# Idle matmuls at start and end, TensorE's update ahead of the fold, and the last batch summed on VectorE

**Profiler page.** How to read it: one execution, slowest core, us unless ns; L and a number is a source line. 1 busy time by engine, 2 the same in 40 slices (tenths; PEclk the granted TensorE clock), 3 DMA queues, 4 the chain that set the end, 5 groups by cost and what they waited for, 6 DMA issues and landing times.

```text
span 753.7 us, 17661 instructions
## 1 busy us (share of the span) xinstructions
PE 652.2 (87%) x4392; PEld 385.5 (51%) x4392; DVE 628.6 (83%) x2592; ACT 394.8 (52%) x873; POOL 330.4 (44%) x379
## 2 busy tenths in 40 slices
PE   1674995677999999999999999999999999999975
PEld 0553663344555555555555555555555555555432
DVE  5998888778889888888888888888888888888763
ACT  6963993022555555555555555555555555555553
POOL 2000006622355555555555555555555555555464
PEclk9999995699999999999999999999999999999988
DMA  7100000103443444434444444444444444442333
GB/s 231 57 0 1 0 0 1 35 29 85 114 93 93 91 91 91 91 91 91 91 91 92 91 91 92 104 98 99 102 98 99 98 98 106 97 96 66 64 66 77
DMA packets 61292, 60.37 MB, mean 80 GB/s; under 512 B 21796, under 2 KB 56724, under 8 KB 60756
## 3 DMA queue, kind: packets, MB, share of 16 engines
q1 hardware_dynamic: 58836, 59.34, 34.5%
q10 hardware_dynamic: 2240, 0.73, 0.4%
q0 software_dynamic: 192, 0.01, 0.0%
HBM read 55.18 MB, written 4.89 MB: 80 GB/s over the span
## 4 chain that ended last, share of the span: by engine, by line
PE 45%; DMA 15%; DVE 15%; issue 10%; POOL 7%; ACT 5%; POOLq 0%; ACTq 0%; DVEq 0%; SPq 0%
PE bank L1310 16%; PE bank L1415 7%; DMA skill_rows<-w_d 6%; DMA feat_parts<-w_d 6%; DVE feat_parts L932 5%; PE bank L1405 4%; PE bank L1406 4%; PE bank L1322 3%; DMA w_d<-wT 3%; POOL feat_parts L439 2%; ACT skill_rows L580 2%; PE bank L1173 2%; PE bank L1211 2%; PE bank L1222 1%; PE bank L1202 1%
## 5 line engine op out<-in xcount | busy, mean ns | idle before, releaser
L580 ACT ACTIVATE skill_rows<-bank,b1T,w_scale 128x512 f32<-128x512 f32 x256 | 198.0, 777 | 80.1 <-PE bank L1406 76.9
L1310 PE MATMUL bank<-feat_parts 128*128 128x256 f32 (+3 forms) x512 | 163.2, 444 | 15.0 <-DVE feat_parts L932 13.1
L1415 PE MATMUL bank<-skill_rows,w_sb 128*64 128x256 f32 x1024 | 122.5, 382 | 0.0
L1310 PEld LDWEIGHTS bank<-feat_parts 128*128 128x128 f32 x512 | 90.1, 192 | 60.6 <-issue 19.1
L418 POOL TENSOR_TENSOR t_z<-t_z,power 128x4 f32<-128x4 f32 x32 | 32.5, 1017 | 176.3 <-DVE t_z L979 176.3
L553 ACT ACTIVATE feat_parts<-bank 128x384 f32<-128x384 f32 (+2 forms) x96 | 36.5, 380 | 114.9 <-DVE feat_parts L938 114.2
L1415 PEld LDWEIGHTS bank<-skill_rows,w_sb 128*64 128x64 f32 x1024 | 71.2, 138 | 35.8 <-ACT skill_rows L580 2.7
L439 POOL TENSOR_TENSOR feat_parts<-skill_rows 128x512 f32<-128x512 f32 x64 | 81.4, 1271 | 13.9 <-DVE skill_rows L1067 13.9
L932 DVE TENSOR_TENSOR_SCAN feat_parts<-same,feat_parts 128x512 f32<-128x512 f32 x62 | 86.9, 1441 | 0.0
L424 POOL TENSOR_TENSOR h_scale<-t_h,power 128x4 f32<-128x4 f32 x32 | 32.4, 1012 | 98.0 <-DVE t_h L1010 98.0
L1067 DVE SCALAR_TENSOR_TENSOR skill_rows<-bank,b2T,feat_parts 128x256 f32<-128x256 f32 x128 | 52.9, 472 | 12.4 <-PE bank L1415 12.4
(11 more groups left out here) (259 smaller groups left out, 1233.7 us busy)
## 6 DMA issues: line engine op xcount, KB each, us to landing
skill_rows<-w_d SPq DMA_DIRECT2D x32, 512.0 KB, 6.2
feat_parts<-w_d SPq DMA_DIRECT2D x32, 512.0 KB, 6.2
same<-factor_d SPq DMA_DIRECT2D x31, 512.0 KB, 3.9
skill_rows<-skill_row_d SPq DMA_DIRECT2D x4, 1024.0 KB, 7.8
out<-o_sb SPq DMA_DIRECT2D x32, 128.0 KB, 5.9
w_sb<-in_L_ffn_W ACTq DMA_DIRECT2D x2, 256.0 KB
w_d<-wT SPq DMA_DIRECT2D x32, 16.0 KB, 1.4
table_k<-table_d SPq DMA_DIRECT2D x9, 2.5 KB
```

Of the source, the lines that this page charges most:

```text
L580: act.activation(hid[:, e, :], h_bank[e % 2][:, :], ACT.Gelu, bias=b1T[:, e:e + 1], scale=w1_scale[:, e:e + 1]).then_inc(ac_gelu, 1)
L1310: last = pe.matmul(n_bank[sc % 2][:, 0:WIDE[sc]], xs[:, k, sc * P:(sc + 1) * P], xs[:, k, sc * P:S], start=(k == 0), stop=(k == NK - 1))
L1415: last = pe.matmul(z_bank[q % 2][n * D:(n + 1) * D, at:at + S // 2], w2_sb[:, e, :], hid[:, e, n * (S // 2):(n + 1) * (S // 2)], start=Tru ...
```

**Old kernel.**

| what | value |
|---|---|
| median of 3 runs | 755.88 us (755.05 to 760.0) |
| the profiled execution, its own time and its span | 755.61 us, 753.7 us |
| busy: TensorE, VectorE, ScalarE, GpSimd | 652.2 us (87%), 628.6 us (83%), 394.8 us (52%), 330.4 us (44%) |
| granted TensorE clock, 115 to 140 us | 0.50 |
| granted TensorE clock, 145 to 710 us | 1.00 |
| granted TensorE clock, 720 to 730 us | 0.74 |
| granted TensorE clock, 740 to 754 us | 0.82 |
| TensorE busy in 400 to 500 us, VectorE busy there | 95.79 us, 88.09 us |
| one turn in the steady part (the same instruction at 395.85 and at 413.99 us) | 18.14 us |
| the two scans of a turn: at 154.32 us, beside no expert work | 2.33 us |
| the two scans of a turn: at 689.59 us, beside GpSimd's addition from 689.25 us | 3.14 us |
| GpSimd's last additions of a batch: halves, `both` | 1.27 us, 0.73 us |

**Task.**

```python
h = tok_ref(x, mask, ...)                  # running counts, then a linear encoding
# attention, a recurrence over the tokens of each sequence:
x_t    = 0.97 * x_state + relu(v_prev @ Dx.T)
x_t    = x_t / max(sum(abs(x_t)), 1e-12)
a_star = einsum('bdn,bn->bd', rho, x_t)
y_t    = relu(ln(a_star) @ Dy.T) * relu(x_t)
v_star = ln(y_t @ E.T)
rho    = 0.97 * rho + ln(v_prev)[:, :, None] * x_t[:, None, :]
h = h + v_star
# experts:
xn = layernorm(h) * gamma + beta
w  = softmax of the 2 largest of (xn @ Wr + br), spread over 8 experts
for e in range(8):
    y = y + (gelu(xn @ W1[e] + b1[e]) @ W2[e] + b2[e]) * w[..., e, None]
out = h + y
```

**Change tried.** TensorE runs idle matmuls (`keep_running`, 128x128 by 128x512 in bf16, into banks whose contents are not used) where it waited: 14 and 28 ahead of the factors, 8 ahead of the first turn, up to 11 in each of turns 0 to 2, 12 in turn B, and 5 ahead of the last fold. In every turn that looks ahead, `fold(i - 4)` comes behind `update(i + 1)` instead of ahead of it, and VectorE does the first half of the scan's input ahead of `finish`. In turns B + 1 and B + 2 the expert pairs are spread in another order, and the hidden products 5 and 7 come earlier. The last batch is summed on VectorE between its weightings, into `last_acc` and `last_both`, and GpSimd's additions for it are gone.

```diff
@@ vector
+            def scan_input(b, k):
+                if k == 0:
+                    dve.wait_ge(ld_factor, 16 * b)
+                dve.wait_ge(pe_pre, NK * b + k + 1)
+                dve.scalar_tensor_tensor(relu_b[:, k, :], n_bank[k][:, :], 0.0, factor[:, 1, :], ALU.max, ALU.mult)\
+                   .then_inc(dv_relu, 1)
             def scan(b):
-                dve.wait_ge(ld_factor, 16 * b)
                 wait(dve, pe_s, C * b)
                 wait(dve, dv_y, 2 * NK * b)
-                for k in range(NK):
-                    dve.wait_ge(pe_pre, NK * b + k + 1)
-                    dve.scalar_tensor_tensor(...)
                 for k in range(NK):
                     dve.wait_ge(dv_relu, NK * b + k + 1)
                     dve.tensor_tensor_scan(xs[:, k, :], factor[:, 0, :], relu_b[:, k, :], 0.0, ALU.mult, ALU.add)\
...
+            def last_sum(q):
+                dve.wait_ge(dv_tm, NP * (B - 1) + q + 1)
+                wait(dve, dv_sum, q - 1)
+                dve.tensor_tensor(last_acc, tm[:, 0, :] if q == 1 else last_acc, tm[:, q, :], ALU.add).then_inc(dv_sum, 1)
+            def last_halves():
+                dve.wait_ge(dv_sum, NP - 1)
+                dve.tensor_tensor(last_both, last_acc[:, 0:S // 2], last_acc[:, S // 2:S], ALU.add).then_inc(dv_sum, 1)
...
                     gate(i, 1)
+                if ahead:
+                    scan_input(i + 1, 0)
                 if done:
                     finish(i - 4)
                 if ahead:
+                    scan_input(i + 1, 1)
                     scan(i + 1)
...
@@ tensor
+            def keep_running(n, idle_bank):
+                for _ in range(n):
+                    pe.matmul(idle_bank[:, :], table_k[:, D:D + P], feat_k[:, 0:S], start=True, stop=True)
+            keep_running(14, bank[1])
             pe.wait_ge(upd_in, 1)
...
                 pe.wait_ge(first_set, 1)
+                keep_running(28, bank[7])
                 pe.wait_ge(factors_in, 1)
...
                     hidden(k, 3, 1 - side)
+                    if ending:
+                        expert_out(k, 0)
                     hidden(k, 4, 1 - side)
+                    if ending:
+                        hidden(k, 5, 1 - side)
+                filling = isinstance(i, int) and i < 3
+                if filling:
+                    keep_running(3, bank[2])
                 if att:
                     values(i)
+                if filling:
+                    keep_running(2, bank[2])
...
                 if rt:
+                    if isinstance(i, int) and i == B:
+                        keep_running(8, n_bank[0])
                     weights_T(t)
...
-                if done:
-                    fold(i - 4)
+                if filling and i < 2:
+                    keep_running(4, bank[2])
                 if isinstance(i, int) and i == 2:
                     expert_parts_T()
                 if ahead:
                     update(i + 1)
-                if mlp:
+                if ending:
+                    hidden(k, 7, 1 - side)
+                if done:
+                    if isinstance(i, int) and i == B:
+                        keep_running(4, n_bank[0])
+                    fold(i - 4)
+                if mlp and not ending:
                     hidden(k, 7, 1 - side)
...
+                if filling:
+                    keep_running(2, bank[6] if i == 2 else bank[2])
                 if att:
                     z_rows(i)
...
             expert_T()
+            keep_running(8, bank[2])
...
             turn(B + 2, False, False, False, True, True, False, 0)
+            keep_running(5, n_bank[0])
             fold(B - 1)
```

More of the change, by code:

```diff
@@ L195, in program @@
         both = sb("both", [P, S // 2])
+        last_acc, last_both = relu_b[:, 0, :], relu_b[:, 1, 0:S // 2]
         o_sb = sb("o_sb", [P, C, D])
@@ L236, in program @@
         dv_x, dv_diag, dv_y, dv_h = sem("dv_x"), sem("dv_diag"), sem("dv_y"), sem("dv_h")
-        dv_relu = sem("dv_relu")
+        dv_relu, dv_sum = sem("dv_relu"), sem("dv_sum")
         dv_gap, dv_w, dv_tm, dv_out, dv_lg = sem("dv_gap"), sem("dv_w"), sem("dv_tm"), sem("dv_out"), sem("dv_lg")
@@ L465, in turn @@
                     weighted_input(i + 1)
-                if mlp:
+                if mlp and (not isinstance(i, int) or i < B + 2):
                     add_pairs(i - 3, 0)
@@ L483, in _ @@
             turn(B + 2, False, False, False, True, True, False, 0)
-            add_pairs(B - 1, 1)
-            add_halves(B - 1)
-            add_experts(B - 1)
         @block.scalar
@@ L919, in first_scan @@
                        .then_inc(dv_x, 1)
+            def scan_input(b, k):
[4 more added lines that the diff above has]
+                   .then_inc(dv_relu, 1)
             def scan(b):
-                dve.wait_ge(ld_factor, 16 * b)
                 wait(dve, pe_s, C * b)
                 wait(dve, dv_y, 2 * NK * b)
-                for k in range(NK):
-                    dve.wait_ge(pe_pre, NK * b + k + 1)
-                    dve.scalar_tensor_tensor(relu_b[:, k, :], n_bank[k][:, :], 0.0, factor[:, 1, :], ALU.max, ALU.mult)\
-                       .then_inc(dv_relu, 1)
                 for k in range(NK):
@@ L1112, in turn @@
                     merge(t, m)
+                final = isinstance(i, int) and i == B + 2
                 if mlp:
@@ L1115, in turn @@
                     weigh(k, 1, 1 - side)
+                if final:
+                    last_sum(1)
                 if att:
@@ L1126, in turn @@
                     weigh(k, 2, 1 - side)
+                    if final:
+                        last_sum(2)
                     weigh(k, 3, 1 - side)
+                if final:
+                    last_sum(3)
+                    last_halves()
                 assert n.n in (0, N_RES) and m.n in (0, N_MLP), (n.n, m.n)
@@ L1425, in fold @@
             def fold(b):
-                pe.wait_ge(po_acc, b + 1)
+                total = both
+                if isinstance(b, int) and b == B - 1:
+                    pe.wait_ge(dv_sum, NP)
+                    total = last_both
+                else:
+                    pe.wait_ge(po_acc, b + 1)
                 if isinstance(b, int):
@@ L1433, in fold @@
                     y = ly[:, 256:512].rearrange("p (n c d) -> p c n d", n=2, c=2)[:, c]
-                    last = pe.transpose(y, both[:, c * P:(c + 1) * P], ident_f[:])
+                    last = pe.transpose(y, total[:, c * P:(c + 1) * P], ident_f[:])
                 last.then_inc(pe_fold, 1)
@@ L1438, in turn @@
                 r, t, k = i - 1, i - 2, i - 3
+                ending = isinstance(i, int) and i > B
                 if att:
@@ L1454, in turn @@
                     hidden(k, 3, 1 - side)
+                    if ending:
+                        expert_out(k, 0)
                     hidden(k, 4, 1 - side)
+                    if ending:
[3 more added lines that the diff above has]
+                    keep_running(3, bank[2])
                 if att:
                     values(i)
+                if filling:
+                    keep_running(2, bank[2])
                 if mlp:
-                    expert_out(k, 0)
+                    if not ending:
+                        expert_out(k, 0)
                     expert_out(k, 1)
                 if rt:
+                    if isinstance(i, int) and i == B:
+                        keep_running(8, n_bank[0])
                     weights_T(t)
```

**Forecast.** Limits: TensorE's low clock at the start, GpSimd's addition beside the scans in steady turns, clock and last-batch sums at the end. 3.5, 2.7 and 2.8 us sum to 9, rounded up to 10: 746 us, range 738 to 753.

**After the run.** Change in run time: -1.4%.

| | before | after |
|---|---|---|
| median of 4 runs | 755.78 us (755.05 to 760.0) | 746.67 us (746.54 to 746.84) |
| ratio, with its 95% interval | | 0.9859 (0.9827 to 0.9891) |
| span of the profiled execution | 753.7 us | 744.8 us |
| VectorE busy, GpSimd busy | 628.6 us, 330.4 us | 645.3 us, 348.4 us |
| mean granted TensorE clock | 0.97 | 0.992 |

The turn is taken over 22 or 23 turns, from the router products of one turn to those of a later one: (674.10 - 257.13) / 23 before, (651.12 - 254.98) / 22 after. The kernel before is not steady from execution to execution: on the chip of the first four experiments it took 754.4 to 755.8 us in 9 of 35 runs and 758.6 to 761.0 us in the other 26, median 759.09 us. So each experiment is read against the runs of before on its own chip.

The account below looks back on a forecast made before the run.

Parts of the forecast that it names:

- the last batch's sums: Behind the last weighting: VectorE's sums replace GpSimd's pair, halves and final addition, counted as 1.8 us.
- The three terms: Start 3.5 us, steady turns 2.7 us over 27 turns, end 2.8 us.
- The start: Before the first scores: idle matmuls raise TensorE's clock, shortening transposes, row broadcasts and first scores, 3.5 us.
- the steady term: 27 steady turns: scans start about 0.4 us earlier, four fifths lost to slower scans; 0.1 us a turn, 2.7 us.
- The end: Turn B and last batch: about 1 us from the held clock, 1.8 us from VectorE's sums; 2.8 us.
- The clock term: From 721.59 us to the logits: holding the clock in turn B shortens TensorE's work by about 1 us.
- The rival: Start: clock stays low, 28 idle matmuls delay factors 7 to 8 us, steady turns give nothing; 762 us; slower 0.04.

Follow-up runs that it names:

- the first four experiments: Kernel before with one part each: new order in turns 0.9964; idle matmuls of start and turns 0 to 2 0.9944; last turns' changes 0.9961; turn B's idle matmuls 0.9984.

**Why the prediction was right.**

The forecast was 746 us, from 755.88; the kernel took 746.67 us, and the median of before was 755.78 us, so 9.1 us were gained where 10 were forecast. The main cause is that three changes that hardly touch one another each take a few microseconds. In the traces 2.4 us are gained by the scores of turn 2, where idle matmuls raised TensorE's clock; 2.7 us in the steady turns, where the scores wait less for the scans; and 3.8 us in the last turns, of which 2.2 us come from the last batch's sums. Put into the kernel before one at a time, the idle matmuls of the start gave a ratio of 0.9944, the new order in the turns 0.9964, the changes of the last turns 0.9961 and the 12 idle matmuls of turn B 0.9984. Their product is 0.9854, the whole change gave 0.9859; as each ratio is uncertain by 0.002 to 0.003, an agreement this close is partly chance.

**The sum: right, partly by luck.** The three terms were 3.5, 2.7 and 2.8 us, 9 us in all, and the traces have 2.4, 2.7 and 3.8 us, 8.9 us in all. So the start was put too high and the end too low, each by 1 us, and the two errors cancel. One more microsecond was added in rounding up to 10, on the reason that the steady term can only go up by much; it did not go up. The base was lucky too. Of the four runs of before on this chip three took about 755.5 us and one 760.0 us; on another chip 26 of 35 took over 758 us, and had the new kernel taken 746.67 us there, it would have gained some 12 us on the median.

**The start: right mechanism, one size wrong.** The prediction said that idle matmuls in TensorE's waits would raise its clock ahead of the factors, worth 3.5 us by shorter transposes, broadcasts and first scores. In the profile after, the granted clock between 120 and 135 us is 0.81 to 0.87 instead of 0.50, and 1.00 from 135 us on, where before it was 0.50 until 145 us. The first scores came in as forecast: 1.6 us were counted, and their row went from 6.48 to 4.85 us. The transposes and broadcasts did not: 0.5 and 1.4 us were counted, and the first scores start only 1.12 us earlier (at 140.51 instead of 141.63 us). The 28 idle matmuls end at 135.61 us, and the first broadcast, whose input came 0.31 us earlier than before, queued behind them.

What the prediction did not have is that the clock can fall a second time. It took the start for one low stretch, as in the profile that it read. The idle matmuls of the start alone gave 4.2 us (ratio 0.9944, 0.9925 to 0.9963): without them the clock fell again in turns 0 to 2 in four of five profiled kernels, to 0.73 and 0.66 on the mean of 180 to 190 us in two of them, and a fall in turn 2 made that turn 2.3 to 2.5 us longer. With them it read 1.00 there in all three.

The Trainium skill, TensorE: Matmul & The Clock Gate, under "What's actually happening", says that the default state is throttled and that activity releases the throttle. The granted clock agrees: 0.50 over 115 to 140 us with 13.4 us of matmul time, 0.82 with 22.0 us, idle ones included.

**The steady turns: right, to the size.** The prediction said that hiding the wait for the fold would start the scans earlier and that about four fifths of it would be lost to slower scans beside GpSimd's addition: 0.1 us a turn, 2.7 us. Measured: 18.13 to 18.01 us a turn, 2.73 us between the traces, 2.7 us with the new order alone. From the start of VectorE's gating to the start of the scans it is 3.92 us before and 3.29 us after, so the scans start 0.63 us earlier, more than the 0.4 us of the prediction. The two scans together went from 2.87 to 3.36 us, so 0.49 us of that, about four fifths, go back. The scores start 0.46 us after the router products instead of 0.59 us. That the addition is what eats the gain is shown by cutting it to 64 of 512 columns: the turn falls to 17.62 us with the new order and to 17.61 us with the old one, and the scores start 0.11 and 0.10 us after the router products. So the addition beside the scans costs 0.4 to 0.5 us a turn, more than three times what the new order gives, and without it the new order gives nothing: TensorE's wait for the fold (0.35 us) only becomes a wait for the centred input (0.40 us), which GpSimd delivers at its own time. The detail of the mechanism was incomplete: the prediction had the scans pay alone. In the new order the first scan begins 0.03 us ahead of the addition, which then takes 2.25 us instead of 1.27, and the second scan takes 2.23 us instead of 1.19.

Before those two runs a turn with the cut addition was expected to take 17.8 us, 0.2 us too much. That counted the 0.34 us for which TensorE stands idle ahead of the scores. But this figure runs from the end of the row before it, the router products, and where the scores have nothing to wait for they start 0.10 us after that row's start, before its end. Counted so, the wait held TensorE's list for 0.49 us, and the turn lost 0.52 us.

**The end: right, and larger than forecast.** The prediction had 1 us from the clock in turn B and 1.8 us from the last batch's sums. The sums gave 2.2 us, with or without idle matmuls: 8.94 us from the first weighting to the output addition became 6.73, about 0.25 us of it by a last fold at the higher clock. The clock term was 1.36 us between the two traces, but the 12 idle matmuls alone could not be told from no change (0.9984, 0.9957 to 1.0011), and in two of the three profiled kernels that have them the clock fell in that turn all the same. That part of the forecast came true in the profile read and is not shown as an effect that one can count on.

**The rival came only in small.** Slower was to follow if the clock stayed low under the 28 idle matmuls. They did delay the broadcast, but by about 0.4 us, since most of them ran at the higher clock: 21 of them took 5.28 us. In the profile of the new kernel with the addition cut, the clock did fall, under the eight idle matmuls ahead of turn 0. They took 3.60 us instead of 1.90, and the first scores started 1.5 us after their input was there.

**What to carry to other kernels.**

Where VectorE scans two arrays in SBUF, look at what GpSimd reads at that time before you shorten a wait ahead of the scan: here four fifths of an earlier start went back under the other engine's instruction. Before hiding a wait, find the next one that stands behind it at the same distance. Read what a wait costs from the start of the row before it to the start of its own row, with and without the wait. Size idle work so that it is over before the useful instruction's input is ready, also if it runs at the lower clock, and judge it over many executions, as one profile may show a clock that fell fewer times than usual.

**What the runs showed of the hardware.**

- A VectorE scan with both inputs in SBUF and a GpSimd addition in SBUF do not run side by side: the one that begins first runs at its own pace and the other is held up. 64 columns on GpSimd took 0.32 us begun ahead of the scan and 1.29 us begun 0.04 us behind it; 512 columns took 1.27 us and 2.25 us in the same two places. The loss is 0.97 and 0.98 us, whatever the size, beside a scan that takes 1.2 us alone. The other way round, a scan begun 0.6 us behind the start of the long addition took 1.77 us. The Trainium skill, SBUF — State Buffer, "Who interferes with whom", says that a VectorE instruction with two SBUF inputs contends with a GpSimd instruction that reads SBUF, that the port pair which the two engines share is an exclusive lock, and that the order of issue decides who blocks. The numbers agree.
- VectorE's steps that make the scan's input read one array from PSUM and one from SBUF, and GpSimd did not hold them up: in the kernel before all 62 lie between 0.680 and 0.692 us, and in the kernel after the one at 394.35 us, with GpSimd's subtraction beside it from the same moment, took 0.69 us.
- TensorE's clock can fall while it is at work. With the new order alone the granted clock is 1.00 over 170 to 175 us, 0.87 over 175 to 180 us and 0.50 over 180 to 185 us, and the gaps in TensorE's rows from 170 to 180 us are no longer than 1.26 us. In the kernel with the start filled, the same turn reads 1.00. In the new kernel with the addition cut, TensorE was busy for the whole of 135 to 140 us, after a wait of 1.11 us, and the granted clock there was 0.61.
